# Side tiles of a graph kernel on SyncE: one in 14 quads in all three gather passes, their indices stored tile by tile, and a bias addition cut in four

## The chip, the cores and the metric

The kernel runs on one core of a Trainium2 chip. The time is that of one execution on the device in microseconds (us); the median of several executions is compared. The engines are TensorE (PE), VectorE (DVE), ScalarE (ACT), GpSimd (POOL) and SyncE (SP), which only issues transfers and waits.

## The reference

Four graph layers over 3125 nodes with 128 features and 100,000 edges, sorted by target. Each layer normalises its input and adds its result to it:

```python
h = relu(layernorm(x)); x = x + L0(h, edge_weight, src, dst)  # messages w*xw[src], summed by target, batch norm
h = relu(layernorm(x)); x = x + L1(h, src, dst, edge_type_8)  # hw[n, r] = h[n] @ weight[r];  sum of hw[src, rel]
h = relu(layernorm(x)); x = x + L2(h, edge_index, att)        # attention, 8 heads: alpha from x[src] and x[dst]
h = relu(layernorm(x)); x = x + L3(h, edge_index, edge_attr_32, ...)
    # scores = sum(Q[dst] * K[src]) * scale + (edge_features @ We + be); softmax by target; V[src]; @ Wo + bo
```

`be`, the vector of eight constants added to the edge scores of L3, is the bias of the change.

## The kernel before

Edges lie in 806 tiles of 128, four tiles to a quad: 202 quads, 0 to 201. After a first layer that scatters messages to memory there are three passes over all quads that gather one table row per edge: the **relation pass** (L1, rows of `rel_table` into `row_ring`, L921 on POOL), the **first attention pass** (L2, `gat_table` into `gat_ring`) and the **second** (L3, `kv_table` into `kv_ring`), both L936. A gathered tile costs POOL one indirect transfer. The rings hold 12 quads; POOL fills the slot of quad q when PE has summed quad q-12 (semaphore `agg`).

**Side tiles.** A few tiles are not POOL's. SP fetches their rows one by one: it loads 16 indices into registers from `side_rows` (`TENSOR_LOAD`), issues one transfer per index into one of the two halves of a buffer `beside` (the tile named `bn` in the trace), and when all 128 rows are there moves the tile into its slot of the ring with one more transfer, counted by `beside_out`. PE (relation pass) or DVE (attention) waits for that count at the tile's quad. In the relation pass, line 793 of the trace is the move into the ring, 788 the row transfers, and the tiles stand in the tuple `SIDE`: 32, 92, ... 752, one in 60 tiles (15 quads), 13 of them, the last in quad 188. SP runs through them in a plain loop, as fast as its waits allow:

```python
for i, t in enumerate(SIDE):
    if i >= 2: sp.wait_ge(beside_out[i % 2], 16 * (i // 2))
    for g in range(0, P, BODY):      # 8 groups: maybe load_keys, 16 indices, 16 row transfers
    sp.wait_ge(beside_in[i % 2], 16 * P * (i // 2 + 1))          # all 128 rows landed
    if t // QUAD >= QUADS: sp.wait_ge(agg, ...)                  # the ring's slot is free
    sp.dma_start(row_ring[:, t % SPAN, :], beside[:, i % 2, 0:F])
```

In the attention passes SP also has to load a transposed one-hot per quad (`turned_all[q]`, L663), into a ring of four, and side tiles are spread over quads: 8 rows behind each of 16 quads (`SIDE_STEPS`), indices for 16 rows every second quad. The move into the ring (L685) waits at L684 for `agg`. `SIDE_ATT` has 11 tiles, the last in quad 182.

**Dense quads.** In the relation pass 18 quads, every ninth from 40 to 193, take no gather: PE and DVE make their rows from the nodes. PE works at quad d in the nine quads before it: 25 blocks in five parts (L1517, quads d-9 to d-5), then after quads d-3 and d-2 the products with the eight relation matrices (L1525), for which DVE has to have made eight masks (L2241). SP loads the keys of each dense quad (`load_keys`, L696) from within the loop above, at a group that depends on the tile's number; the first waits for `parts_set`, which DVE signals when it has split the nodes in three parts.

**Around the relation pass.** `rel_table` is made block by block: PE multiplies (L1230), ACT and DVE each copy a half out of PSUM (L1131, L2140), SP stores it (L771). Then DVE makes flags for the attention, adds `be` to all scores (`V.tensor_tensor(sc_t, sc_t, rep(be[:], T), ALU.add)`, L2221), splits the nodes and starts on the dense quads. At the end, from quad 196 on, PE closes one bank of sums after each quad (L1345) and DVE adds it to X and normalises it (L2269 and after), in six parts; their products give `gat_table`, and the first gather of L2 follows.

**Indices of side tiles.** Three times (`side_store`, `side_load`) SP writes the indices of the next pass's side tiles to memory (`side_all`, L638), waits, and reads them back as rows (`side_rows`, L645).

Of the kernel before, what the change touches and what calls it, by code (L numbers as in the profile page):

```python
# [30 lines left out]
NB = -(-N // P)  # L31
# [10 lines left out]
BODY = 16  # L42
QUAD = 4
HALF = 8
T = -(-(E // P + 1 + NB) // BODY) * BODY
# [33 lines left out]
REL_BUFS = 7  # L79
SIDE_FROM, SIDE_STEPS = 5, 16  # L80
SIDE_ROWS = P // SIDE_STEPS
SIDE_ATT = tuple(QUAD * (SIDE_FROM + SIDE_STEPS * (i + 1) + 1) + QUAD - 1 for i in range(11))
SIDE_L0_FROM, SIDE_L0_LAG = 12, 4
SIDE_L0 = tuple(QUAD * (SIDE_L0_FROM - SIDE_L0_LAG + SIDE_STEPS * i) + QUAD - 1 for i in range(9))
OHT = 4
# [23 lines left out]
DENSE_STEP = 9  # L109
DENSE_FROM = END_AT + 12  # L110
DENSE = tuple(range(DENSE_FROM + DENSE_STEP, LAST_Q - 2, DENSE_STEP))
SIDE = tuple(t - (QUAD if t // QUAD in DENSE else 0) for t in range(32, T_REAL - 24, 60))
DENSE_TILES = tuple(QUAD * q + j for q in DENSE for j in range(QUAD))
DENSE_HOTS, WORK_MASKS = 6, 2
DENSE_PARTS = tuple(range(-(-NB * i // 5), -(-NB * (i + 1) // 5)) for i in range(5))
# [13 lines left out]
def gnn(nc, a, out):  # L129
    ctx = ExitStack()  # L130
    with ctx:
# [215 lines left out]
        def rep(ap, n):  # L347
            return ap.rearrange("p (o k) -> p o k", o=1).to_broadcast([ap.shape[0], n, ap.shape[1]])
# [247 lines left out]
        def _(sp):  # L596
# [34 lines left out]

            msgs_p = msgs.rearrange("(p t) w -> p (t w)", t=TM)

            def side_store(idx, tiles):

                k = len(tiles)
                with nc.allow_non_contiguous_dma("one index of each partition, for the rows of a tile"):
                    sp.dma_start(side_all[0:k, :].rearrange("i p -> p i"), idx[:, tiles[0]:tiles[-1] + 1:tiles[1] - tiles[0]])\  # L638
                        .then_inc(side_idx, 16)

            def side_load(tiles, n):

                k = len(tiles)
                sp.wait_ge(side_idx, 32 * n + 16)
                sp.dma_start(side_rows[0:k, :], side_all[0:k, :]).then_inc(side_idx, 16)  # L645

            def side_indices(idx, tiles, n):

                side_store(idx, tiles)
                side_load(tiles, n)  # L650
                sp.wait_ge(side_idx, 32 * n + 32)

            def load_turned(n, table, ring):

                at = at_beside[n]

                m = int(n)
                width = ring.shape[2]
                rows = ()
                for q in range(NQ_FULL):  # L660
                    if q >= OHT:
                        sp.wait_ge(got, at_got[n] + q - OHT + 1)
                    sp.dma_start(oht_ring[q % OHT], turned_all[q]).then_inc(msg_in[q % OHT], 16)  # L663
                    if q == SIDE_FROM:
                        for i in range(TABS):
                            sp.wait_ge(tab_out[i], 16 * tab_at[m][i])
                    i, k = divmod(q - SIDE_FROM, SIDE_STEPS)
                    if 0 <= i < len(SIDE_ATT):
                        if k == 0:
                            sp.wait_ge(beside_out[i % 2], 16 * (at[i % 2] + i // 2))  # L670
                        if k % 2 == 0:
                            _, rows = nc.values_load_multi_w_load_instructions(
                                side_rows[i:i + 1, SIDE_ROWS * k:SIDE_ROWS * (k + 2)], engines=[ENG.SP], min_val=0,
                                max_val=NB * P - 1,
                                skip_runtime_bounds_check_because="the indices point to rows of the table")
                        for j in range(SIDE_ROWS):
                            row = SIDE_ROWS * k + j
                            sp.dma_start(beside[row:row + 1, i % 2, 0:width],
                                         table[bass.ds(rows[SIDE_ROWS * (k % 2) + j], 1), :]).then_inc(beside_in[i % 2], 16)
# [44 lines left out]
            for i, q in enumerate(ORDER):  # L724
                if 0 <= i - NQ_FULL // 2 < len(DENSE):
                    k = i - NQ_FULL // 2
                    with nc.allow_non_contiguous_dma("the indices of four tiles, one after the other"):
                        sp.dma_start(dense_all[k].rearrange("(j p) -> p j", p=P),
                                     idx_b[:, QUAD * DENSE[k]:QUAD * DENSE[k] + QUAD]).then_inc(dense_out, 16)
                if i == 1:  # L730
                    sp.wait_ge(tiles_set, 1)
                    sp.wait_ge(gap_out, 16 * 2 * NB)
                    sp.wait_ge(tail_out, 32)
                    side_store(idx_a, SIDE_L0)
                if i == 4:
                    side_load(SIDE_L0, 0)
                if i == 7:
                    sp.wait_ge(side_idx, 32)
                if q < NQ_A:
                    scatter_beside(q)  # L740
                sp.wait_ge(oht_rdy, i + 1)
                sp.dma_start(turned_all[q], onehot_tq[:, i % TURNED, :, :].rearrange("p q c -> p (q c)"))\
                    .then_inc(msg_in[i % TURNED], 16)
                if q >= NQ_A:
                    j = q - NQ_A
                    sp.wait_ge(stage_rdy, j + 1)
                    sp.dma_start(late_msgs[j], stage[:, j % STAGES, :, :].rearrange("p s w -> p (s w)"))\
                        .then_inc(stage_out[j % STAGES], 16)
# [14 lines left out]
                    sp.wait_ge(msgs_done, 1)  # L763
                load_half(h * HALF, h % RING)

            side_indices(idx_b, SIDE, 1)

            for b in range(NB):
                sp.wait_ge(h_out, NB + b + 1)
# [25 lines left out]
            for k in keys:  # L795
                load_keys(k)

            side_indices(idx_a, SIDE_ATT, 2)

            for i, bs in enumerate(GAT_STORES):  # L800
                sp.wait_ge(h_out, 2 * NB + bs.stop)
# [795 lines left out]
        def _(dve):  # L1597
# [37 lines left out]
            def block_out(n, b, put):  # L1635

                dve.wait_ge(h_mm, n * NB + b + 1)
                put(b, pout(b)).then_inc(h_out, 1)
# [736 lines left out]
```

## Time and profile before

| | us |
|---|---|
| median of 3 runs (4463.62 to 4466.17) | 4464.51 |
| the profiled execution's own time | 4475.0 |
| its span | 4473.0 |
| relation pass, first gather to last gather's issue | 1401.7 to 2325.8 |
| first attention pass, the same | 2344.9 to 3344.3 |
| second attention pass, the same | 3412.9 to 4418.1 |

The profiled execution lies 10.5 us above the median; all positions below are in us from the start of its span. POOL is busy for 69% of the span, PE for 73%. SP is not counted as busy, since it only issues and waits: its time is read from its timeline and its list of waits.

### The profile page before, as it was taken

To read this page: it belongs to the slowest core of one execution; us is meant where nothing else is said; L and a number is where in the kernel's file an instruction comes from. 1 tells how busy PE (TensorE), PEld (TensorE's weight loads), DVE (VectorE), ACT (ScalarE), POOL (GpSimd) and SP (SyncE) were. 2 spreads that over 40 slices of the span, in tenths; PEclk is the share of its full clock that TensorE was granted. 3 is DMA by queue.
4 is the path that set the end of the run, shared out by engine and by line. 5 is a ranking of instruction groups with operands and counts; after the bars stand their busy time and mean duration, and the time that the engine had idled before them with its cause. 6 is when DMAs were issued, how large, how long until landed. Compare 5 with 4: busy or idle time off the path is not lost. (4 is left out here: it accounts for less than half of the span.)

```text
span 4473.0 us, 81819 instructions
## 1 busy us (share of the span) xinstructions
PE 3259.0 (73%) x18711; PEld 2707.3 (61%) x18711; DVE 2550.4 (57%) x6675; ACT 1506.1 (34%) x3935; POOL 3089.0 (69%) x3183
## 2 busy tenths in 40 slices
PE   5775544555956488888876888987986777777777
PEld 5765444545953356665656776876874666566665
DVE  8863333333743355455544555555556777777777
ACT  3221111110005334444443444444434444444442
POOL 1657777777723777777767777777763777777773
PEclk7577766777977699999976667567576888887888
DMA  4444367337933122222234444444433555555553
GB/s 132 184 127 137 134 120 120 135 131 248 377 126 142 50 62 62 62 60 61 62 73 109 112 110 113 112 110 114 111 92 110 161 158 164 157 163 165 159 162 89
DMA packets 288248, 567.87 MB, mean 127 GB/s; under 512 B 86169, under 2 KB 109627, under 8 KB 286590
## 3 DMA queue, kind: packets, MB, share of 16 engines
q0 software_dynamic: 114704, 268.05, 22.6%
q1 hardware_dynamic: 162708, 277.50, 19.9%
q10 hardware_dynamic: 10378, 17.13, 1.1%
q8 instruction: 176, 2.88, 0.3%
q14 instruction: 282, 2.31, 0.2%
HBM read 410.30 MB, written 150.02 MB: 125 GB/s over the span
## 5 line engine op out<-in xcount | busy, mean ns | idle before, releaser
L905 POOL DMA_INDIRECT msgs<-work,idx_a x797 | 766.6, 962 | 280.9 <-issue 232.1
L921 POOL DMA_INDIRECT work<-rel_table,idx_b x721 | 705.5, 979 | 357.5 <-issue 352.9
L936 POOL DMA_INDIRECT work<-kv_table,idx_a x795 | 764.1, 961 | 263.6 <-issue 259.4
L936 POOL DMA_INDIRECT work<-gat_table,idx_a x795 | 758.2, 954 | 260.3 <-issue 259.0
L1012 ACT ACTIVATE arena<-iota,dst_local 128x128 f32<-128x128 f32 x1616 | 513.9, 389 | 531.6 <-PE banks L1270 519.3
L1283 PE MATMUL banks<-work,arena 128*128 128x136 f32 x3232 | 647.6, 362 | 35.2 <-DVE work L1731 28.5
L1283 PEld LDWEIGHTS banks<-work,arena 128*128 128x128 f32 x3232 | 582.3, 261 | 104.0 <-issue 89.7
L1456 PE MATMUL banks<-nodes,work 128*128 x1616 | 320.5, 361 | 343.7 <-ACT work L1093 343.6
L1456 PEld LDWEIGHTS banks<-nodes,work 128*128 128x128 f32 x1616 | 281.9, 262 | 388.4 <-issue 388.1
L1141 ACT ACTIVATE arena<-iota,dst_local 128x128 f32<-128x128 f32 x808 | 257.4, 390 | 484.4 <-PE banks L1551 478.7
L1270 PE MATMUL banks<-nil 128*128 128x272 bf16 x1616 | 415.5, 349 | 0.0
L2077 DVE TENSOR_TENSOR work<-banks,arena 128x512 f32<-128x512 f32 x202 | 139.4, 690 | 483.0 <-PE banks L1456 474.6
L1093 ACT ACTIVATE work<-banks 128x512 f32<-128x512 f32 x202 | 120.4, 597 | 672.9 <-DMA turned_all<-work 639.3
L1551 PE MATMUL banks<-work,arena 128*128 128x128 f32 x1616 | 242.9, 300 | 135.3 <-DMA work<-rel_table,idx_b 98.7
L1551 PEld LDWEIGHTS banks<-work,arena 128*128 128x128 f32 x1616 | 226.2, 210 | 168.9 <-issue 155.7
L1719 DVE TENSOR_TENSOR acc<-acc,banks 128x544 f32 x404 | 286.0, 708 | 64.1 <-issue 35.8
L1517 PE MATMUL banks<-work 128*128 128x512 bf16 x900 | 277.5, 391 | 44.4 <-DVE work L2237 44.4
L1019 ACT ACTIVATE arena<-arena,ones 128x512 f32<-128x512 f32 x404 | 291.6, 722 | 13.1
L2237 DVE TENSOR_SCALAR work<-nodes,thr,node_no 128x512 bf16<-128x512 f32 x450 | 240.1, 562 | 71.2 <-PE banks L1517 53.2
L2285 DVE TENSOR_TENSOR work<-banks,work 128x32 f32<-128x32 f32 x202 | 38.6, 191 | 378.7 <-DMA work<-gat_table,idx_a 371.0
L1469 PE MATMUL banks<-work,arena 128*128 128x128 f32 x1680 | 196.6, 280 | 77.3 <-DVE arena L2098 74.8
L1469 PEld LDWEIGHTS banks<-work,arena 128*128 128x128 f32 x1680 | 193.7, 195 | 80.5 <-issue 80.4
(368 smaller groups left out, 5766.2 us busy)
## 6 DMA issues: line engine op xcount, KB each, us to landing
work<-msgs SPq DMA_DIRECT2D x105, 516.0 KB, 6.4
attr<-turned_all SPq DMA_DIRECT2D x204, 256.0 KB
turned_all<-work SPq DMA_DIRECT2D x202, 256.0 KB
w_rel<-turned_all SPq DMA_DIRECT2D x200, 256.0 KB
bn<-rel_table SPq DMA_DIRECT2D x1664, 0.5 KB
bn<-gat_table SPq DMA_DIRECT2D x1408, 0.5 KB
bn<-kv_table SPq DMA_DIRECT2D x1408, 1.0 KB
msgs<-bn SPq DMA_DIRECT2D x1152, 0.5 KB
```

Source lines behind the costliest of these rows:

```text
L905: nc.gpsimd.indirect_dma_start(msgs_all, bass.IndirectOffsetOnAxis(ap=idx_a[:, t:t + 1], axis=0), msg_ring[:, t % SPAN, :], None).then_inc ...
L921: nc.gpsimd.indirect_dma_start(row_ring[:, t % SPAN, :], None, rel_table, bass.IndirectOffsetOnAxis(ap=idx_b[:, t:t + 1], axis=0)).then_in ...
L936: nc.gpsimd.indirect_dma_start(ring[:, t % SPAN, :], None, table, bass.IndirectOffsetOnAxis(ap=idx_a[:, t:t + 1], axis=0)).then_inc(quad_d ...
L1012: ins = nc.scalar.activation(span_oh[:, q % QUADS, t % QUAD, :], iota[:, :], ACT.Abs, bias=dst_local[:, t:t + 1], scale=-1.0)
L1019: nc.scalar.activation(span_oh[:, q % QUADS, :, :], span_oh[:, q % QUADS, :, :], ACT.Relu, bias=ones[:, 0:1], scale=-1.0).then_inc(oh_rdy, 1)
L1270: ins = nc.tensor.matmul(sum_sets[:, at + 2 * h:at + 2 * h + 2, 0:F + HEADS], nil[:, 0:P], nil.rearrange("p (a w) -> p a w", a=2), start=f ...
L1283: nc.tensor.matmul(quad_sums[:, bass.ds(places[j], 1), :], span_oh[:, q % QUADS, j, :], sum_rows(QUAD * (q % QUADS) + j), start=False, sto ...
L1456: ins = nc.tensor.matmul(ps_got[i % DEEP][:, j, :], onehot_tq[:, i % TURNED, j, :], nodes[:, bass.ds(blocks[j], 1), :], start=True, stop=True)
L1469: ins = nc.tensor.matmul(block_sums[:, bass.ds(blocks[HALF * (h % 2) + j], 1), :], onehot[:, h % AHEAD, j, :], msg_seq[:, h % RING, j, 0:F ...
L1517: ins = nc.tensor.matmul(spare_bank, part[:, b, :], dense_hot[:, n % DENSE_HOTS, :], start=(b == 0 and i == 0), stop=(b == NB - 1 and i == 2))
L1551: ins = nc.tensor.matmul(block_sums[:, bass.ds(blocks[QUAD * (q % QUAD) + j], 1), :], rel_oh[:, q % REL_BUFS, j, :], row_ring[:, (QUAD * q ...
L1719: V.tensor_tensor(at, at, sum_sets[:, sum_set(q):sum_set(q) + QUAD, 0:F + HEADS], ALU.add)\
```

## The change

Side tiles come more often. In the relation pass one tile in 56 is a side tile (14 quads), moved by four where it would fall in a dense quad: 14 tiles, in quads 8, 22, 36, 50, ... 176, 190. In both attention passes a side tile takes 14 quads instead of 16, at 9 or 10 rows behind a quad: 13 tiles, the last in quad 188. The side tiles of the first layer stay at 9. As `SIDE` has no constant step any more, `side_store` writes each tile's indices with a transfer of its own, and a running count `side_sent` replaces the fixed numbers of the waits. The addition of `be` moves from before the dense quads to the making of `rel_table`, in four pieces behind four of DVE's copies.

```diff
-SIDE_ATT = tuple(QUAD * (SIDE_FROM + SIDE_STEPS * (i + 1) + 1) + QUAD - 1 for i in range(11))
+ATT_SIDE_STEPS = 14
+SIDE_ATT = tuple(QUAD * (SIDE_FROM + ATT_SIDE_STEPS * (i + 1) + 1) + QUAD - 1 for i in range(13))
...
-SIDE = tuple(t - (QUAD if t // QUAD in DENSE else 0) for t in range(32, T_REAL - 24, 60))
+SIDE = tuple(t - (QUAD if t // QUAD in DENSE else 0) for t in range(32, T_REAL - 24, 56))
...
             def side_store(idx, tiles):
+                with nc.allow_non_contiguous_dma("one index of each partition, for the rows of a tile"):
+                    for i, t in enumerate(tiles):
+                        sp.dma_start(side_all[i].rearrange("(p o) -> p o", o=1), idx[:, t:t + 1]).then_inc(side_idx, 16)
+                side_sent[0] += 16 * len(tiles)
...
-                    sp.dma_start(side_all[0:k, :].rearrange("i p -> p i"), idx[:, tiles[0]:tiles[-1] + 1:tiles[1] - tiles[0]])\
-                        .then_inc(side_idx, 16)
...
-                    i, k = divmod(q - SIDE_FROM, SIDE_STEPS)
+                    i, k = divmod(q - SIDE_FROM, ATT_SIDE_STEPS)
...
-                        for j in range(SIDE_ROWS):
-                            row = SIDE_ROWS * k + j
+                        for row in range(P * k // ATT_SIDE_STEPS, P * (k + 1) // ATT_SIDE_STEPS):
+                            if row % BODY == 0:
+                                _, rows = nc.values_load_multi_w_load_instructions(
+                                    side_rows[i:i + 1, row:row + BODY], engines=[ENG.SP], min_val=0,
...
             for b in range(made, NB):
                 block_out(1, b, rel_out)
+                i = b - made
+                if i < 4:
+                    ts = slice(i * (T // 4), (i + 1) * (T // 4))
+                    V.tensor_tensor(sc_t[:, ts, :], sc_t[:, ts, :], rep(be[:], T // 4), ALU.add)
...
-            V.tensor_tensor(sc_t, sc_t, rep(be[:], T), ALU.add)
```

On VectorE, the end of the making of `rel_table` and the start of the flags stood like this before (`work<-banks` is the copy of half a block; lines of the kernel before):

```order
L1622 RECIPROCAL col<-col 128x12
L1624 SCALAR_TENSOR_TENSOR col<-col 128x12
L2140 COPY work<-banks 128x512 x15
L2177 COPY arena<-acc 128x512 x2
L2183 TENSOR_TENSOR flags<-arena 128x4x127
```

The addition stood later, right ahead of the split of the nodes:

```order
L2198 MEMSET arena 8x1
L2201 TENSOR_SCALAR attr<-arena 8x816 x3
L2221 TENSOR_TENSOR scores<-scores,be 128x6528
L2251 CAST work<-nodes 128x640
L2254 TENSOR_TENSOR nodes<-nodes,work 128x640
```

Now the first place reads (line numbers of the changed kernel are a few higher):

```order
L1625 RECIPROCAL col<-col 128x12
L1627 SCALAR_TENSOR_TENSOR col<-col 128x12
L2143 COPY work<-banks 128x512
L2181 TENSOR_TENSOR scores<-scores,be 128x1632
L2143 COPY work<-banks 128x512
L2181 TENSOR_TENSOR scores<-scores,be 128x1632
L2143 COPY work<-banks 128x512
L2181 TENSOR_TENSOR scores<-scores,be 128x1632
L2143 COPY work<-banks 128x512
L2181 TENSOR_TENSOR scores<-scores,be 128x1632
L2143 COPY work<-banks 128x512 x11
L2184 COPY arena<-acc 128x512 x2
```

The four pieces stand behind the copies of blocks 10 to 13, and nothing stands between the link rows and the split of the nodes any more.

On SyncE, the end of the relation pass's side tiles, the indices for the attention and the stores of `gat_table` stood like this before:

```order
L788 DMA bn<-rel_table 1x128
L793 DMA work<-bn 128x128
L638 DMA side_all<-idx_a 128x11x1
L645 DMA side_rows<-side_all 11x128
L802 DMA gat_table<-acc 128x12x136
```

Now:

```order
L791 DMA bn<-rel_table 1x128
L796 DMA work<-bn 128x128
L641 DMA side_all<-idx_a 128x1 x13
L648 DMA side_rows<-side_all 13x128
L805 DMA gat_table<-acc 128x12x136
```

The move `work<-bn` is the fourteenth here and was the thirteenth; thirteen stores of 128 indices stand where one of 1408 stood.

## Rows read from the trace of the kernel before

**Rows 1.** The page, groups of instructions: line, tiles, count | busy, mean ns | idle before.

```profile
L905 POOL DMA_INDIRECT msgs<-work,idx_a x797 | 766.6, 962 | 280.9 <-issue 232.1
L921 POOL DMA_INDIRECT work<-rel_table,idx_b x721 | 705.5, 979 | 357.5 <-issue 352.9
```

**Rows 2.** Windows, POOL's gathers of the relation pass alone: busy (count), PE clock, DMA share.

```profile
1613.00:2326.00 713.00, 541.93 (x562) 0.92 0.24 61
```

**Rows 3.** Waits of SP, 1395 to 2340 us: total, times, longest; four of seven.

```profile
SPq L801 <- DVE s_dst L2266: 52.3, 1, 52.3
SPq L793 <- DMA bn<-rel_table: 12.9, 13, 1.2
SPq L645 <- DMA side_all<-idx_a: 10.9, 1, 10.9
SPq L696 <- DVE nodes L2256: 7.3, 1, 7.3
```

**Rows 4.** Timeline of SP in the relation pass: start, length, instruction.

```profile
1402.21 1.62 SPq L788 DMA_DIRECT2D bn<-rel_table  x4
...
1465.46 0.51 SPq L793 DMA_DIRECT2D work<-bn  x1
...
1604.78 0.50 SPq L793 DMA_DIRECT2D work<-bn  x1
...
2252.58 0.35 SPq L696 DMA_DIRECT2D nodes<-dense_all  x1
...
2270.03 0.50 SPq L793 DMA_DIRECT2D work<-bn  x1
```

**Rows 5.** Timeline of PE in the relation pass, [idle before <-releaser].

```profile
1467.88 2.07 PE L1551 MATMUL banks<-work,arena 128*128 128x128 f32 x8 [21.65 <-DMA work<-bn]
...
2283.12 3.47 PE L1551 MATMUL banks<-work,arena 128*128 128x128 f32 x16 [2.92 <-DMA work<-rel_table,idx_b]
...
2295.14 1.05 PE L1551 MATMUL banks<-work,arena 128*128 128x128 f32 x8
...
2307.93 0.63 PE L1345 MATMUL banks<-nil 128*128 128x512 bf16 x1
```

**Rows 6.** Timeline of DVE and POOL at the end of the relation pass.

```profile
2281.44 3.67 DVE L2241 SCALAR_TENSOR_TENSOR arena<-nodes,banks 128x512 f32<-128x512 f32 x6
...
2308.60 0.69 DVE L2269 TENSOR_TENSOR X<-X,banks 128x512 f32<-128x512 f32 x1 [12.57 <-PE banks L1345]
...
2327.47 0.69 DVE L2269 TENSOR_TENSOR X<-X,banks 128x512 f32<-128x512 f32 x1 [0.22 <-PE banks L1345]
...
2331.10 0.81 DVE L2269 TENSOR_TENSOR X<-X,banks 128x640 f32<-128x640 f32 x1
...
2344.87 0.94 POOL L936 DMA_INDIRECT work<-gat_table,idx_a  x1 [18.13 <-issue]
```

**Rows 7.** Timeline of DVE: a copy of `rel_table`, and the addition of `be`.

```profile
1379.09 0.69 DVE L2140 COPY work<-banks 128x512 f32<-128x512 f32 x1 [1.14 <-PE banks L1230]
...
1547.84 6.96 DVE L2221 TENSOR_TENSOR scores<-scores,be 128x6528 f32<-128x6528 f32 x1
```

**Rows 8.** Instructions of the index stores: duration ns min/median/max, first and last start.

```profile
L638 SPq DMA_DIRECT2D side_all<-idx_a x2: 379/752/1124, 247.7 to 2270.6; - x2
```

**Rows 9.** Waits of SP, 2340 to 4320 us (both attention passes).

```profile
SPq L684 <- PE banks L1270: 164.4, 22, 12.8
```

**Rows 10.** Timeline of SP and DVE in the first attention pass.

```profile
2443.99 0.50 SPq L685 DMA_DIRECT2D work<-bn  x1
...
2762.47 0.35 SPq L663 DMA_DIRECT2D w_rel<-turned_all  x1
...
2780.28 0.35 SPq L663 DMA_DIRECT2D w_rel<-turned_all  x1
...
3237.15 0.50 SPq L685 DMA_DIRECT2D work<-bn  x1
...
3253.90 0.19 DVE L2285 TENSOR_TENSOR work<-banks,work 128x32 f32<-128x32 f32 x1 [0.80 <-PE banks L1263]
```

More of the change, by code:

```diff
@@ L632, in _, with side_load, side_indices @@
             msgs_p = msgs.rearrange("(p t) w -> p (t w)", t=TM)
+            side_sent = [0]
             def side_store(idx, tiles):
-                k = len(tiles)
-                with nc.allow_non_contiguous_dma("one index of each partition, for the rows of a tile"):
-                    sp.dma_start(side_all[0:k, :].rearrange("i p -> p i"), idx[:, tiles[0]:tiles[-1] + 1:tiles[1] - tiles[0]])\
-                        .then_inc(side_idx, 16)
-            def side_load(tiles, n):
-                k = len(tiles)
-                sp.wait_ge(side_idx, 32 * n + 16)
+                with nc.allow_non_contiguous_dma("one index of each partition, for the rows of a tile"):
+                    for i, t in enumerate(tiles):
+                        sp.dma_start(side_all[i].rearrange("(p o) -> p o", o=1), idx[:, t:t + 1]).then_inc(side_idx, 16)
+                side_sent[0] += 16 * len(tiles)
+            def side_load(tiles):
+                k = len(tiles)
+                sp.wait_ge(side_idx, side_sent[0])
                 sp.dma_start(side_rows[0:k, :], side_all[0:k, :]).then_inc(side_idx, 16)
-            def side_indices(idx, tiles, n):
+                side_sent[0] += 16
+            def side_indices(idx, tiles):
                 side_store(idx, tiles)
-                side_load(tiles, n)
-                sp.wait_ge(side_idx, 32 * n + 32)
+                side_load(tiles)
+                sp.wait_ge(side_idx, side_sent[0])
             def load_turned(n, table, ring):
@@ L670, in load_turned @@
                             sp.wait_ge(beside_out[i % 2], 16 * (at[i % 2] + i // 2))
[L671 to L675, printed above, removed]
-                        for j in range(SIDE_ROWS):
-                            row = SIDE_ROWS * k + j
+                        for row in range(P * k // ATT_SIDE_STEPS, P * (k + 1) // ATT_SIDE_STEPS):
+                            if row % BODY == 0:
+                                _, rows = nc.values_load_multi_w_load_instructions(
+                                    side_rows[i:i + 1, row:row + BODY], engines=[ENG.SP], min_val=0,
+                                    max_val=NB * P - 1,
+                                    skip_runtime_bounds_check_because="the indices point to rows of the table")
                             sp.dma_start(beside[row:row + 1, i % 2, 0:width],
-                                         table[bass.ds(rows[SIDE_ROWS * (k % 2) + j], 1), :]).then_inc(beside_in[i % 2], 16)
+                                         table[bass.ds(rows[row % BODY], 1), :]).then_inc(beside_in[i % 2], 16)
                     if 0 <= i - 1 < len(SIDE_ATT) and k == 0:
@@ L735, in _ @@
                 if i == 4:
-                    side_load(SIDE_L0, 0)
+                    side_load(SIDE_L0)
                 if i == 7:
-                    sp.wait_ge(side_idx, 32)
+                    sp.wait_ge(side_idx, side_sent[0])
                 if q < NQ_A:
@@ L764, in _ @@
                 load_half(h * HALF, h % RING)
-            side_indices(idx_b, SIDE, 1)
+            side_indices(idx_b, SIDE)
             for b in range(NB):
@@ L796, in _ @@
                 load_keys(k)
-            side_indices(idx_a, SIDE_ATT, 2)
+            side_indices(idx_a, SIDE_ATT)
             for i, bs in enumerate(GAT_STORES):
```

## Prediction

> **What bounds the kernel now.** I read the groups of the page first, then POOL's gathers by windows, then SP's list of waits and its timeline. POOL's idle time before its gathers is put down almost wholly to issue, the fixed 0.3 us ahead of each, and not to another engine; the longest piece in the row of L921, 138 of 358 us, is the wait before the pass [rows 1]. From 1613 to 2326 us POOL issues 562 gathers in 713 us, 1.27 us each, without a break [rows 2]. So gathers set the pace, and a tile taken from POOL looks like 1.27 us won.
>
> But the relation pass has a second chain that is just as full: SP's. Its waits inside the pass are 12.9 us for the landing of the rows (13 times, about 1 us each) and 7.3 us once for `parts_set`; there is no row in which it waits for `agg` or for its buffer, which is what it would do if it ran ahead; the three rows not shown are waits on stores of tables, before and after [rows 3]. From its first row transfer at 1402.21 to its thirteenth move into the ring at 2270.03 it works through [rows 4]. The first tile took 63.25 us, the next two 139.32 with the 7.3 in them, so 66.0 each; the last ten 66.53 each (2270.03 - 1604.78, by ten). PE, paced by POOL, needs 15 quads for about the same. A quad costs POOL 4 gathers, less side tile and dense quads: 15 quads are 60 - 1 - 6.7 = 52.3 gathers, 66.4 us at 1.27. Two chains of 66.5 and 66.4 us run side by side.
>
> In the attention passes SP has room: 22 times it waits at L684 for PE to free the ring's slot, 164.4 us together, 7.5 us a tile [rows 9].
>
> **The change, part by part. Relation pass.** Fourteen quads are 56 - 1 - 6.2 = 48.8 gathers, 61.9 us for POOL. SP's work for a tile stays: 128 row transfers, 8 loads of indices, one move. So SP needs 66.5 us where POOL needs 61.9, and there are 14 such tiles. The fourteenth is for quad 190, and PE waits for it by name.
>
> When does it come? SP's start depends on the last store of `rel_table`, and there the pieces of the bias stand: 6.96 / 4 = 1.74 us each [rows 7]. A copy takes 0.69 and DVE then idles 1.14 in steady state [rows 7], so a piece costs 0.6 more than its gap. The four stand where the pipeline is still filling, and PE is two blocks ahead: below nothing is lost, above four pieces in full, 7 us. I take 0.3, near the lower end, since a lag of 4 x 0.6 = 2.4 us meets two buffers of blocks and 1.14 us of idle time per block behind it. The removal at the old place gives back 6.96 us before `parts_set`, which SP waited 7.3 us for; I let the wait go. Then: 1402.2 + 0.3 + 63.3 + 2 x 66.0 + 11 x 66.5 = 2329.6. From move to PE's use took 2.4 us when PE was waiting (1465.46 to 1467.88) [rows 4, 5]. PE starts quad 190 at 2332.0.
>
> Before, it started it at 2284.9: the row of 16 matmuls at 2283.12 holds quads 189 and 190, and the 64 products of the last dense quad follow quads 190 and 191 [rows 5]. That is 47.1 us late. What comes back: POOL has by then gathered all that is left, as the ring lets it run 12 quads ahead and the pass ends with 201. Back to back, PE needs from quad 190 to the end of quad 192 with the last dense products 11.3 us (2284.85 to 2296.19), then four quads of 1.05, then 0.6 to close the first bank [rows 5]: 16.1, where 23.7 went by (2284.9 to 2308.60 [rows 6]). DVE starts its first part 39.6 us late.
>
> One more thing is late: the masks of the last dense quad. Its keys were loaded at 2252.58 [rows 4], its masks were ready 32.5 us later, at 2285.11 [rows 6], just in time. Now SP loads these keys at the sixth of eight groups of the fourteenth tile, that is five groups of 8 us behind the thirteenth move, about 2263 + 41 = 2304; masks at 2336.2, 3.9 after they are wanted. So 43.5.
>
> DVE's six parts took 22.5 us from first to last start (2308.60 to 2331.10), paced by POOL; the last step, with nothing to wait for, took 3.6 (2327.47 to 2331.10) [rows 6]. Five steps of 3.8 give back 3.5. From the last part to the first gather of L2, 13.8 us, stays. The relation pass thus ends 40.0 us late.
>
> **Stores of indices.** One store was issued in 0.38 to 1.12 us [rows 8], and SP then waited 10.9 for its landing [rows 3]. Thirteen or fourteen take 5 to 16 us to issue and carry as many elements in all. After the relation pass SP would be through at 2329.6 + 16 + 10.9 + some 3 us for the load, at most 2360; the first store of `gat_table`, for which it waited 52.3 us [rows 3], is wanted near 2375. The other two stores also stand ahead of waits. For the first layer's nine I bound the cost by 0 and 9 x 0.38 = 3.4 us and take 0, since POOL there is held by issue alone [rows 1]. If the cover after the relation pass were gone, the price would be those 16 us.
>
> **Attention.** Each pass saves two gathers of 1.26 us (79.3 us from move to move, ten periods from 2443.99 to 3237.15, for 63 gathers [rows 10]), 5.0 together. SP: four quads with 32 rows took 17.81 us (2762.47 to 2780.28 [rows 10]), so 71.2 for 128 rows with 16 loads of the one-hot, and 0.8 less with 14, plus 0.5 for the move; without its hiccups I put it near 70.5. POOL needs 55 x 1.26 = 69.2. SP loses 1.3 us a tile, 16 us over twelve. Its lead: the move at 3237.15 is 16.8 us ahead of the score that needs it (3253.90 [rows 10]), and some 5 of these go to landing and PE's product. The lead of 11.5 is used up near the end, and POOL's ring hides the rest. I take 2 us of loss in all, between 0 and, with SP as the only bound, 32. Attention: -3.
>
> **Sum.** 40 - 3 = +37 on the profiled execution's 4475.0, so 4512; on the median, which is 10.5 lower, **4501.5 us**.
>
> **The rivals.** *SP is not the bound (faster).* If SP's 66.5 us are not its own work but follow POOL or the transfers' engines, a tile would take 62 us with 14 quads, and five gathers fewer would show: 4464.5 - 6.3 = 4458. For it: 66.5 and 66.4 are suspiciously equal. Against it: the list of waits, and the same 128 rows in attention, where the quads are other ones, at nearly the same cost. It decides at a period of 62.8 us or less (1465.5 + 13 x 62.8 + 2.4 = 2284). Chance 0.05.
>
> *No change.* If the transfer engines were what gathers wait for, it would not matter who issues them, and the time would stay at 4464.5. Against it: they are busy for 0.24 of the relation pass [rows 2]. Chance 0.03. The Trainium skill, "DMA: Bandwidth & Descriptors", section "Issuing engines are not separate DMA queues", says that transfers of all issuers share the same engines and that a second issuer saves only the issuer's own time, usually a small thing. By that rule the change would win nothing; the share of 0.24 says that here issue is the whole cost, on POOL as on SP.
>
> *SP bounds attention too.* With no catch-up after its last tile each pass loses what SP loses beyond its lead: at 2.5 us a tile 30 - 11.5 = 18, so 2 x (18 - 2.5) = +31 in place of -3: 4536. The lead of 11.5 us and POOL's 12 quads speak against it. Chance 0.07.
>
> *PE stays slow behind its wait.* After a wait PE's eight matmuls took 2.07 us, a clock of half speed, where they take 1.05 at full [rows 5]. If it ran so from quad 190 to 196, seven quads cost 7 us more and the dense products about as much: 4515. But behind a wait of 2.92 us the next two quads took 3.47 together, and then 1.05 came back [rows 5]. The skill's page "TensorE: Matmul & The Clock Gate", Part 1, has the array at half rate after idling until it has been kept busy again; by the rule this case is likelier than by the row. Chance 0.12.
>
> **How the numbers follow.** My forecast has 0.73. Its own range: the period of a tile 66.0 to 66.9 (+-5), the pieces 0 to 7, the masks 0 to 4, attention -5 to +8: 4490 to 4515. With the slow PE, the range for 8 in 10 is 4488 to 4525; outside it lie the faster rival, no change, and attention bound by SP. A difference under 0.2% (9 us) can hardly be told from none here. Faster 0.05, same 0.03, slower 0.92.
>
> **What would show it.** Right: SP's moves of the relation pass still 66 us apart, fourteen of them; PE waiting at `bn` in most of the later side tiles, longest at quad 190; POOL stopped by `agg` or done long before PE; the first gather of L2 near 2385; both attention passes within a few us of a thousand; no wait for `parts_set`. Wrong: a period near 62 us; or a first gather of L2 before 2350; or attention passes longer by 10 us and more, with PE or DVE waiting for the one-hots. What would make me wrong above all is a limit on the rows that I have not seen, one that eases when POOL gathers less.

## The result, and the profile after

The changed kernel takes **4512.2 us** (median of 4 runs, 4510.54 to 4513.83) against 4465.34 of the kernel before beside it (4 runs, 4463.62 to 4469.23): a ratio of **1.0104**, 95% interval [1.0086, 1.0121]. It is slower by 1%, as forecast, and the time lies 10.7 us above the 4501.5 of the forecast, inside its range. The profiled execution took 4511.84 us, with a span of 4510.0. Three executions of the runs below were far slower than the others of their kernel (13543.65 us with attention alone changed, 4597.39 and 4802.75 of the kernel before); they are in the medians, but not in the ratios.

Lines of the changed kernel are about three higher than before: L796 moves a side tile into the ring, L699 loads keys, L924 gathers in the relation pass, L1554 sums a quad on PE, L1520 makes a dense quad's rows, L2247 makes its masks, L2275 adds a part to X. 

The page's groups of POOL's gathers, for [rows 1]: count, busy time, mean ns, idle time.

```profile
L924 POOL DMA_INDIRECT work<-rel_table,idx_b x720 | 694.3, 964 | 386.7 <-issue 361.5
L939 POOL DMA_INDIRECT work<-gat_table,idx_a x793 | 757.1, 955 | 288.1 <-issue 285.4
L939 POOL DMA_INDIRECT work<-kv_table,idx_a x793 | 761.6, 960 | 263.1 <-issue 260.4
```

POOL's gathers in the window of [rows 2] (busy time and count, granted clock of PE, DMA share, GB/s):

```profile
1613.00:2326.00 713.00, 522.01 (x544) 0.91 0.23 59
```

POOL has one gather fewer to do in the relation pass, and yet did 544 in the stretch in which it did 562 before. Its idle time grew by 29 us, most of it since the ring holds it: its waits for PE's sums in this pass were 4.6 us before and are now

```profile
POOL work L924 <- PE banks L1554: 25.1, 17, 8.5
```

SP's waits in the relation pass of the changed kernel, 1395 to 2390 us (total, times, longest), for [rows 3]:

```profile
SPq L804 <- DVE s_dst L2272: 29.9, 1, 29.9
SPq L796 <- DMA bn<-rel_table: 15.4, 14, 1.4
SPq L648 <- DMA side_all<-idx_a: 9.5, 1, 9.5
SPq L805 <- DVE s_dst L2272: 4.7, 1, 4.7
```

SP's timeline, for [rows 4]: the first move, the third, the thirteenth, the last load of keys, the fourteenth move.

```profile
1467.28 0.51 SPq L796 DMA_DIRECT2D work<-bn  x1
...
1599.26 0.50 SPq L796 DMA_DIRECT2D work<-bn  x1
...
2266.22 0.50 SPq L796 DMA_DIRECT2D work<-bn  x1
...
2307.23 0.36 SPq L699 DMA_DIRECT2D nodes<-dense_all  x1
...
2332.58 0.50 SPq L796 DMA_DIRECT2D work<-bn  x1
```

Fourteen moves, 66.6 us apart (865.3 us by 13 periods); the wait for the split of the nodes has gone, none for `agg` has come. SP is never idle in the pass, except for the landing of its rows.

PE's waits from 1460 to 2360 us, first of the kernel before:

```profile
PE banks L1551 <- DMA work<-rel_table,idx_b: 73.8, 31, 9.0
PE banks L1517 <- DVE work L2237: 44.4, 18, 7.0
PE banks L1523 <- DVE arena L2241: 35.1, 15, 3.2
PE banks L1551 <- DMA work<-bn: 32.3, 2, 21.7
```

and of the changed kernel:

```profile
PE banks L1520 <- DVE work L2243: 92.9, 18, 11.8
PE banks L1526 <- DVE arena L2247: 57.1, 18, 3.2
PE banks L1554 <- DMA work<-bn: 38.8, 2, 21.6
```

PE's wait for POOL's gathers has fallen out of the top (it is 31.9 us now). In its place stand waits for DVE's work on the dense quads. The wait for side tiles (`bn`) has hardly grown: two times, as before. DVE for its part waits for the keys of the dense quads, in the same stretch of the kernel before and of the changed one:

```profile
DVE work L2227 <- DMA nodes<-dense_all: 25.0, 8, 5.8
DVE work L2233 <- DMA nodes<-dense_all: 72.6, 14, 10.8
```

At the end of the pass, PE's timeline (for [rows 5]):

```profile
2313.24 1.01 PE L1520 MATMUL banks<-work 128*128 128x512 bf16 x2 [4.99 <-DVE work L2243]
...
2335.14 1.95 PE L1554 MATMUL banks<-work,arena 128*128 128x128 f32 x16
2340.27 0.39 PE L1526 MATMUL banks<-nil 128*128 128x512 bf16 x1 [3.18 <-DVE arena L2247]
...
2350.38 4.08 PE L1554 MATMUL banks<-work,arena 128*128 128x128 f32 x32
```

and DVE and POOL (for [rows 6]):

```profile
2310.67 0.44 DVE L2233 TENSOR_SCALAR work<-nodes 128x512 int32<-128x512 int32 x1 [3.81 <-DMA nodes<-dense_all]
...
2335.34 1.29 DVE L2247 SCALAR_TENSOR_TENSOR work<-nodes,banks 128x512 f32<-128x512 f32 x2 [4.15 <-PE banks L1520]
2336.55 3.67 DVE L2247 SCALAR_TENSOR_TENSOR arena<-nodes,banks 128x512 f32<-128x512 f32 x6
...
2356.03 0.69 DVE L2275 TENSOR_TENSOR X<-X,banks 128x512 f32<-128x512 f32 x1 [4.76 <-PE banks L1348]
...
2375.08 0.82 DVE L2275 TENSOR_TENSOR X<-X,banks 128x640 f32<-128x640 f32 x1 [1.18 <-PE banks L1348]
...
2388.83 0.94 POOL L939 DMA_INDIRECT work<-gat_table,idx_a  x1 [46.64 <-issue]
```

The row at 2335.14 holds quads 189 and 190; PE doesn't wait ahead of it. It is late because DVE read the last keys only at 2310.67, after a wait for the transfer that SP issued at 2307.23. From these keys the path goes over DVE's first work for the dense quad, PE's five dense parts and the masks to the products. SP's chain does set the end of the pass, but over another wire than the forecast named.

In attention, SP's waits from 2390 to 4460 us (for [rows 9]), and PE's in the same stretch:

```profile
SPq L667 <- PE banks L1266: 104.8, 54, 7.4
...
SPq L687 <- PE banks L1273: 13.7, 2, 7.9
```

```profile
PE banks L1266 <- DMA w_rel<-turned_all: 115.6, 67, 3.9
...
PE banks L1266 <- DMA attr<-turned_all: 63.1, 46, 3.8
```

Of SP's room at the moves, 164.4 us in 22 waits before, 13.7 us are left, and PE now waits for one-hots 113 times, where it had no such wait before.

Positions of all profiled runs, from the first gather of each pass (us; "relation" is from its first gather to the first gather of attention, "attention" from there to the end of the span):

| run | first gather | relation | attention | span |
|---|---|---|---|---|
| before | 1401.7 | 943.2 | 2128.1 | 4473.0 |
| before, again | 1396.7 | 942.5 | 2124.7 | 4463.9 |
| changed | 1403.4 | 985.5 | 2121.2 | 4510.0 |
| changed, again | 1402.4 | 985.4 | 2124.8 | 4512.7 |
| relation as before (60 tiles) | 1401.6 | 939.0 | 2128.0 | 4468.6 |
| the same, attention every 15 quads | 1399.2 | 938.7 | 2124.3 | 4462.1 |
| one side tile in 58 | 1405.7 | 951.8 | 2128.0 | 4485.5 |
| without the 14th tile | 1401.8 | 975.8 | 2124.7 | 4502.3 |
| half of SP's rows | 1406.0 | 937.4 | 2120.9 | 4464.2 |
| keys earlier | 1399.2 | 995.6 | 2121.5 | 4516.3 |
| keys earlier from the third on | 1404.5 | 978.2 | 2128.2 | 4511.0 |
| bias at its old place | 1400.4 | 983.1 | 2125.0 | 4508.5 |
| attention every 16 quads | 1398.8 | 984.7 | 2124.9 | 4508.4 |
| attention every 14 quads alone | 1400.2 | 945.3 | 2128.7 | 4474.2 |

The relation column repeats to 1 us where a kernel ran twice; the first gather and the attention column move by up to 5 and 3.6 us without any edit. So the change's effect is the relation column: +42.6 us (means of two).

### The profile page after: what moved, and what is told of

Its sections match the earlier page's. It is cut to its first block and busy times, and to the rows that moved or that the text cites. A ratio compares the mean times of both kernels' runs of the same rounds, so it can differ in the third digit from the quotient of the medians.

```text
span 4510.0 us, 83820 instructions
## 1 busy us (share of the span) xinstructions
PE 3242.7 (72%) x18711; PEld 2695.1 (60%) x18711; DVE 2557.3 (57%) x6678; ACT 1503.7 (33%) x3935; POOL 3074.4 (68%) x3178
## 5 line engine op out<-in xcount | busy, mean ns | idle before, releaser
L924 POOL DMA_INDIRECT work<-rel_table,idx_b x720 | 694.3, 964 | 386.7 <-issue 361.5
L1286 PE MATMUL banks<-work,arena 128*128 128x136 f32 x3232 | 631.7, 356 | 35.0 <-DVE work L1734 24.8
L1286 PEld LDWEIGHTS banks<-work,arena 128*128 128x128 f32 x3232 | 573.5, 257 | 90.6 <-issue 76.0
L1520 PE MATMUL banks<-work 128*128 128x512 bf16 x900 | 288.3, 404 | 92.9 <-DVE work L2243 92.9
L1554 PE MATMUL banks<-work,arena 128*128 128x128 f32 x1616 | 235.3, 295 | 98.5 <-DMA work<-rel_table,idx_b 58.0
L1554 PEld LDWEIGHTS banks<-work,arena 128*128 128x128 f32 x1616 | 221.9, 207 | 127.5 <-issue 114.4
L1472 PEld LDWEIGHTS banks<-work,arena 128*128 128x128 f32 x1680 | 195.5, 197 | 79.3 <-issue 78.9
L1266 PE MATMUL banks<-nodes,w_rel 128*128 x800 | 133.6, 318 | 138.2 <-DVE arena L2353 71.2
```

Of the source, the lines that this page charges most:

```text
L924: nc.gpsimd.indirect_dma_start(row_ring[:, t % SPAN, :], None, rel_table, bass.IndirectOffsetOnAxis(ap=idx_b[:, t:t + 1], axis=0)).then_in ...
L1286: nc.tensor.matmul(quad_sums[:, bass.ds(places[j], 1), :], span_oh[:, q % QUADS, j, :], sum_rows(QUAD * (q % QUADS) + j), start=False, sto ...
L1472: ins = nc.tensor.matmul(block_sums[:, bass.ds(blocks[HALF * (h % 2) + j], 1), :], onehot[:, h % AHEAD, j, :], msg_seq[:, h % RING, j, 0:F ...
L1520: ins = nc.tensor.matmul(spare_bank, part[:, b, :], dense_hot[:, n % DENSE_HOTS, :], start=(b == 0 and i == 0), stop=(b == NB - 1 and i == 2))
L1554: ins = nc.tensor.matmul(block_sums[:, bass.ds(blocks[QUAD * (q % QUAD) + j], 1), :], rel_oh[:, q % REL_BUFS, j, :], row_ring[:, (QUAD * q ...
```

## The experiments

The kernels of one group ran on one chip with the kernel before, whose medians there were 4468.7, 4467.8 and 4474.1 us; compare ratios across groups.

**The kernel before, again** (first group).

> The kernel before, unchanged, profiled a second time: the first profiled execution took 4475.0 us, 10 us over the median of the timed ones, and the sum of the prediction stands on it. If that profile was a chance slow one, this one is near 4465 us and shows in which stage the 10 us lay. If the profile itself costs 10 us, it is near 4475 again.

Measured: 4465.92 us in its profiled execution, span 4463.9. The profile from which the forecast was made (4475.0) lay 9.1 us above this one: 5.0 in the work ahead of the relation pass, 0.7 in it, 3.4 in attention. The program is the same, so these 9 us are no cost of the kernel: 22 of 23 executions of it on the chip of this run took 4464.6 to 4475.7 us.

**Relation pass as before, the rest of the change kept.**

```diff
-SIDE = tuple(t - (QUAD if t // QUAD in DENSE else 0) for t in range(32, T_REAL - 24, 56))
+SIDE = tuple(t - (QUAD if t // QUAD in DENSE else 0) for t in range(32, T_REAL - 24, 60))
```

> The changed kernel with the relation pass's side tiles every 60 tiles again (13 of them); attention at 14 quads, indices tile by tile and the bias in pieces stay. Theory (SyncE's chain of 14 tiles of 66.4 us in the relation pass is the whole loss): SyncE's thirteenth move back near 2264 to 2270 us, first gather of the first attention pass within 3 us of 2345, and the rest as in the changed kernel, 3 to 7 us faster than before: ratio 0.9985 to 0.9995. Rival (SyncE as the bound of the attention passes costs a good part of it): ratio over 1.002.

Measured: 4466.59 us (12 runs), ratio 0.9992 [0.9984, 1.0001]. All that the change loses hangs on the spacing of the relation pass's side tiles; bias, stores of indices and attention together are worth nothing that the total time can show. SP's wait for the split has gone here too:

```profile
SPq L699 <- DVE nodes L2262: 0.4, 1, 0.4
```

Its moves from the third on come 7 us earlier than in the first profile of before, and the relation pass is 4 us shorter. The run "Attention every 14 quads alone" below differs from this one only in the place of the bias: there SP waits 6.6 us for the split and the relation stretch is 945.3 us, against 939.0 here. So at 60 tiles the moved addition does shorten the pass, by 4 to 6 us in the traces; the total times (ratios 0.9992 and 1.0002) have intervals that overlap.

**Half of SP's rows.** In the relation pass's 14 side tiles every second row is not fetched, so its output is not the layer's; POOL, PE and DVE have the same work.

```diff
-                    for j in range(BODY):
+                    for j in range(0, BODY, 2):
```

> The changed kernel, but SyncE fetches only every second row of each side tile of the relation pass (64 of 128 transfers; the other rows of these 14 tiles hold old data). Theory (SyncE's own issue of 128 rows sets the 66.4 us): a tile then needs some 39 us of SyncE, it runs ahead and waits for agg, moves come every 62 us at GpSimd's pace, first gather of the first attention pass at 2338 to 2345 us, ratio to the kernel before 0.997 to 1.000. Rival (the 66 us follow something else, the pass's pace or the transfer engines): moves stay 66 us apart, ratio 1.009 to 1.011.

Measured: 4464.9 us, ratio 0.9995 [0.9985, 1.0004]; relation stretch 937.4. SP's waits:

```profile
SPq L796 <- PE banks L1555: 216.1, 10, 29.1
SPq L805 <- DVE s_dst L2273: 89.7, 1, 89.7
```

Now SP runs ahead and waits for `agg`, 216 us in 10 moves, and the whole loss is gone. So SP's own issue of rows is the cause, not POOL's and not the ring. It also shows what the denser tiles could have won at best with a free SP. Against the kernel with 60 tiles and the same place of the bias (939.0, and 938.7 in the run with attention every 15 quads) 937.4 is some 1.5 us less, about the one gather that is saved; the rest of the way from 942.5 and 943.2 comes with the moved addition.

**Keys earlier.** The keys of each dense quad are loaded three groups earlier in SP's loop.

```diff
-if keys and DENSE[keys[0]] - 2 * DENSE_STEP <= t // QUAD - 2 * QUADS + 2 * g // BODY:
+if keys and DENSE[keys[0]] - 2 * DENSE_STEP - 6 <= t // QUAD - 2 * QUADS + 2 * g // BODY:
```

> The changed kernel, with the keys of each dense quad loaded three groups of 16 rows (24 us) earlier in SyncE's loop. Theory (SyncE's chain as a whole is late; the keys are only one of two wires on which it reaches TensorE): TensorE then waits at the side tiles (for bn) instead of at the dense quads, the fourteenth move stays near 2333 us, and at most the 4 to 6 us of late masks come back: ratio to the kernel before 1.009 to 1.0105. Rival (the late keys alone hold the pass up, the side tiles would be in time): most of the 44 us comes back, ratio 1.000 to 1.003.

Measured: 4521.62 us, ratio 1.0122 [1.0107, 1.0137]. PE's waits:

```profile
PE banks L1554 <- DMA work<-bn: 135.8, 14, 24.5
...
PE banks L1520 <- DVE work L2243: 19.6, 16, 3.7
```

and SP's:

```profile
SPq L699 <- DVE nodes L2262: 17.7, 1, 17.7
```

The wait changes its name: PE now waits for side tiles 14 times, as the forecast had it (though for 8.6 us at quad 190, which is not the longest). The kernel is no faster, since SP meets the split of the nodes 17.7 us too early and its fourteenth move comes 10.7 us later. That mixes two effects, so the next run parts them.

**Keys earlier from the third on** (third group).

```diff
-if keys and DENSE[keys[0]] - 2 * DENSE_STEP <= t // QUAD - 2 * QUADS + 2 * g // BODY:
+if keys and DENSE[keys[0]] - 2 * DENSE_STEP - (6 if keys[0] >= 2 else 0) <= t // QUAD - 2 * QUADS + 2 * g // BODY:
```

> The changed kernel with the keys of the dense quads, from the third on, loaded three groups (some 24 us) earlier in SP's loop; the first two stay where they are, so that SP doesn't wait for the split of the nodes. If the late keys only name the wait and SP's rows set the time, PE waits for the side tiles instead, the fourteenth move stays at 2330 to 2334 and only the last dense quad's masks, now in time, give back 4 to 5 us: first attention gather 2383 to 2385, time 4506 to 4509. Rival: the keys themselves are what the relation pass waits for, then most of the 47 us comes back: 4475 to 4490.

Measured: 4514.1 us, ratio 1.0087 [1.0072, 1.0103], the changed kernel beside it 1.0088. PE's waits:

```profile
PE banks L1554 <- DMA work<-bn: 97.3, 12, 21.7
...
PE banks L1520 <- DVE work L2243: 35.9, 16, 11.2
```

SP's fourteenth move is issued at 2331.8, as without the edit, and the first attention gather comes 50.9 us behind it in place of 56.2. So the late keys cost about 5 us in the trace (the relation column falls by 7.3, of which 1.9 lie ahead of that move). The total time shows none of it: the attention column happens to be at its upper value in this profile, and the gain stays unconfirmed by the median. The rival, by which the keys hold back most of the 47 us, is out: they only decide at which wait PE meets SP's lag.

**Without the fourteenth tile** (second group).

```diff
-SIDE = tuple(t - (QUAD if t // QUAD in DENSE else 0) for t in range(32, T_REAL - 24, 56))
+SIDE = tuple(t - (QUAD if t // QUAD in DENSE else 0) for t in range(32, T_REAL - 60, 56))
```

> The changed kernel without its fourteenth side tile of the relation pass (the last one is in quad 176; quad 190 is gathered by POOL whole; the keys of the last dense quad, which hung on that tile, are loaded behind the loop). If the loss is a lag that grows by 4 to 5 us with each tile of SP's and is paid once, at the last tile, then taking one tile away gives back a whole tile less what POOL catches up: quad 176 is reached about 66 us earlier than quad 190 was, 14 quads ahead of it, so PE is still 38 to 42 us late there, and from there POOL, which is already full, lets PE catch up at PE's own pace, 1.05 us a quad, up to the ring's 12 quads: 4470 to 4485, 30 to 40 us below the changed kernel. Rival: the late keys and masks of the dense quads alone hold PE back (they hang on the same chain but not on the tile's rows), then leaving the last tile's rows out changes little: 4500 to 4512.

Measured: 4511.05 us (4504.39 to 4516.24), ratio 1.0097 [1.0082, 1.0112]; relation stretch 975.8, 9.6 less than the changed kernel's. The profiled execution is the fastest of its four, so the median does not confirm the 9.6. My 30 to 40 us are not there; the time is where the rival put it, but its reason (keys) has been excluded above. What I had overlooked is how slowly PE catches up. PE starts the first part of the dense quads 184 and 193, nine quads apart, in this run at

```profile
2268.82 0.59 PE L1520 MATMUL banks<-work 128*128 128x512 bf16 x2 [1.10 <-DVE work L2243]
...
2305.78 0.59 PE L1520 MATMUL banks<-work 128*128 128x512 bf16 x2 [1.10 <-DVE work L2243]
```

and with 60 tiles, where POOL sets the pace, at

```profile
2211.92 1.01 PE L1520 MATMUL banks<-work 128*128 128x512 bf16 x2 [2.13 <-DVE work L2243]
...
2252.55 1.01 PE L1520 MATMUL banks<-work 128*128 128x512 bf16 x2 [3.53 <-DVE work L2243]
```

Nine quads with a dense one take PE 37.0 us at its best (with no side tile or gather to wait for) and 40.6 at POOL's pace. At quad 176 PE was already 55.6 us behind the kernel with 60 tiles (2272.2 against 2216.6), with only thirteen tiles fetched; in the 26 quads that were left it got back 18.6 of them (the first attention gather is 37.0 us later). The lag is made over the whole pass, and the fourteenth tile adds at most those 9.6 us to what can't be recovered.

**One side tile in 58** (third group): 13 tiles, the last in quad 182.

```diff
-SIDE = tuple(t - (QUAD if t // QUAD in DENSE else 0) for t in range(32, T_REAL - 24, 56))
+SIDE = tuple(t - (QUAD if t // QUAD in DENSE else 0) for t in range(32, T_REAL - 24, 58))
```

> The changed kernel with the relation pass's side tiles every 58 tiles: 13 of them, the last in quad 182. If what counts is how late SP's last move is against POOL's pace and how few quads are left to catch up in, the thirteenth move comes at about 2264, PE reaches quad 182 some 26 us later than with 60 tiles (2242), and in the 20 quads that are left it gets back 0.7 us each, as the kernel without the fourteenth tile did (18.6 us in 26 quads): first attention gather 10 to 16 us later, time 4476 to 4484. Rival: only the fourteenth tile costs anything, then 13 tiles are free wherever they stand: 4464 to 4468.

Measured: 4480.88 us, ratio 1.0015 [1.0006, 1.0024]; relation stretch 951.8, 12.8 more than with 60. As many tiles as before, two tiles closer: the loss is there, between the two. The spacing against SP's 66.5 us for a tile costs without any fourteenth tile. (PE starts quad 182 at 2274.9, 32.9 us later than with 60, 4.1 of them from a later start of the pass; the 28.8 fall to 12.8 in 20 quads.)

**Bias at its old place** (second group).

```diff
-                i = b - made
-                if i < 4:
-                    ts = slice(i * (T // 4), (i + 1) * (T // 4))
-                    V.tensor_tensor(sc_t[:, ts, :], sc_t[:, ts, :], rep(be[:], T // 4), ALU.add)
...
+            V.tensor_tensor(sc_t, sc_t, rep(be[:], T), ALU.add)
```

> The changed kernel with the whole bias addition at its old place, ahead of the split of the nodes. If the removal there took 7 us out of SP's chain (the wait for the split nodes), SP waits 7 us there again, all moves behind it come 6 to 7 us later, and the kernel takes 5 to 7 us more than the changed one, less about 1 us that the four pieces cost where they stand now: 4516 to 4519. Rival: the wait was never in the chain, since its lead is eaten up elsewhere: no difference, 4510 to 4513.

Measured: 4510.75 us, ratio 1.0098 [1.0085, 1.0111]: the rival. With the addition back, SP waits for the split

```profile
SPq L699 <- DVE nodes L2259: 0.5, 1, 0.5
```

and no longer 7.3 us: with 14 quads its third tile stands in quad 36, not 38, so the rule that places the first keys fires a group (8 us) later. At 14 quads the wait goes away with the spacing, and the moved addition has nothing left to save.

**Attention every 16 quads** (second group).

```diff
-ATT_SIDE_STEPS = 14
-SIDE_ATT = tuple(QUAD * (SIDE_FROM + ATT_SIDE_STEPS * (i + 1) + 1) + QUAD - 1 for i in range(13))
+ATT_SIDE_STEPS = 16
+SIDE_ATT = tuple(QUAD * (SIDE_FROM + ATT_SIDE_STEPS * (i + 1) + 1) + QUAD - 1 for i in range(11))
```

> The changed kernel with attention's side tiles every 16 quads, 11 of them, as before; relation pass as changed. If the two passes gained about 3 us by the change, the stretch from the first attention gather to the end is 2124 to 2128 in place of 2121, and the time 4514 to 4518. Rival: SP at its limit in attention costs what the two gathers save, then the stretch stays at 2121 to 2122 and the time at 4512. SP waits at the moves for PE again, some 150 us in 22 waits, in both cases.

Measured: 4513.02 us, ratio 1.0101 [1.0088, 1.0114], attention 2124.9; the changed kernel had 2121.2 and 2124.8. No difference that can be told.

**Attention every 14 quads alone** (third group): the changed kernel with `SIDE` at 60 and the bias at its old place.

> The kernel before with the denser side tiles in the attention passes alone (every 14 quads, 13 tiles, indices stored tile by tile); relation pass and bias addition as before. If four gathers fewer save 5 us and SP's lag costs 2, the time is 3 us under that of before, 4461 to 4465, and the moves stand 70.5 us apart. Rival: what the gathers save is lost to SP, no difference: 4465 to 4469. SP waits about 7 us for the split of the nodes, as in the kernel before.

Measured: 4478.23 us beside 4474.11, ratio 1.0002 [0.9993, 1.0012]: the rival, no difference. SP's room at the moves is gone here as well:

```profile
SPq L687 <- PE banks L1273: 12.9, 3, 6.5
```

**Relation every 60 tiles, attention every 15 quads** (second group): the version that leaves SP some room everywhere.

> The changed kernel with the relation pass's side tiles every 60 tiles as before, and attention's every 15 quads, 12 of them: SP's 71 us for a tile then stand against 74.3 us of POOL's (59 gathers of 1.26). If SP as the bound costs attention something at 14 quads, this one takes as long as or less than the same kernel at 14 quads: a stretch from the first attention gather to the end of 2119 to 2121, 4463 to 4466. Rival: the lead and POOL's ring hide all of SP's lag at 14 quads; then one gather fewer is saved in each pass, the stretch is 2.5 us longer than there, 2123 to 2124, and the time 4467 to 4469.

Measured: 4463.8 us, ratio 0.9992 [0.9982, 1.0002]. The attention column, 2124.3, is where the rival put it, so the time, which is lower than the rival had it, doesn't come from attention; the relation stretch is 938.7, 4 us under that of before, as with 60 tiles above. No version here is shown to be faster than the kernel before.

**The changed kernel, again** (third group).

> The changed kernel itself once more, beside these: 4510 to 4514, with the stretch from the first attention gather to the end at 2121 to 2125. If its first time was chance, something else.

Measured: 4514.9 us, ratio 1.0088 [1.0073, 1.0104], relation stretch 985.4.

## Why the forecast came out slower, and where its steps missed

- **SP's chain, 66.5 us a tile against POOL's 61.9: right.** 66.6 measured, over thirteen periods. With that the rivals by which the time falls or stays are out. The runs with half the rows and with 60 and 58 tiles show it from three sides. SP's fourteenth move was put at 2329.6 (the sum comes to that with 66.53 a tile; with 66.5, as written, to 2329.3) and came at 2332.6, of which 1.4 is a later start of the pass.
- **PE waits for the fourteenth side tile by name: wrong.** It waits at the masks and first parts of the dense quads, whose keys SP issues between the same rows. I had seen these keys (2304 forecast, 2307.2 measured) but only as an addition at the last dense quad; DVE waits for them at 14 of the 18, 72.6 us together (8 and 25.0 before). The end of the pass came out near the forecast because both wires hang on one chain: quad 190 at 2336 for 2332.0, DVE's first part at 2356.0 for 2352.1, the first attention gather at 2388.8 for 2384.9. The two runs with earlier keys move the wait from one to the other.
- **What comes back after quad 190: right in sum.** The forecast let PE's first closed bank come 7.6 us less late than quad 190, the masks take 3.9 of that and DVE's parts return 3.5. Against the forecast the kernel is 4.0 us late at quad 190 and 3.9 at DVE's first part and at the gather, so nothing else was lost. Inside, two misses cancel. From quad 190 to the masks' products 2.7 us more went by than before and not 3.9, as PE had taken up the masks of before only 1.3 us after they were ready; behind that 6.5 came back and not 7.6. Nor do the masks wait for the keys themselves: DVE makes them from PE's own last part (its row at 2335.34 waits 4.15 us for PE), and PE waits 3.2 us for them at every dense quad. That the fourteenth tile is where the time is lost was wrong: without it the trace gets 9.6 us back, and the loss at quad 176 was already there.
- **The wait for the split of the nodes vanishes: right in effect, wrong in reason.** At 14 quads the spacing moved the first keys, and the bias edit gave nothing (a relation stretch of 983.1 with the addition back, 985.5 with the pieces). At 60 tiles it is the bias edit that takes the wait away, for 4 to 6 us of the relation stretch.
- **The pieces of the bias, 0.3 us: too small.** Each took 1.85 us, not 1.74, and from the copy of block 10 to the first relation gather 31.6 to 31.9 us went by in four kernels with the pieces, 31.2 and 30.0 in the two runs of before. But the two other kernels without the pieces took 30.4 (attention alone) and 32.0 (bias at its old place), so a price of some 1 us, inside the bounds 0 to 7, is not clear of chance.

```profile
1374.60 1.85 DVE L2181 TENSOR_TENSOR scores<-scores,be 128x1632 f32<-128x1632 f32 x1
```

- **Stores of indices hidden: right.** SP is back at its wait for the first store of `gat_table` 29.9 us early.
- **Attention -3: not there.** In ten profiles with 14 quads the column averages 2125.1, in the three with 16 quads 2125.9, each with a spread of some 8 and 3 us; alone on the kernel before, the edit measures 1.0002. If the gathers saved their 5 us, the term of 2 us for SP's lag would have to be about 4 to 5; no run measures it by itself. Its lead is used up (13.7 us of waits left) and PE waits for one-hots, as the rival of SP as the bound had it, but without its 31 us. Why two gathers fewer in each pass save nothing, although POOL hardly waits for another engine there (5.2 us for PE in both passes), is open.
- **Sum: +37 on the profiled execution, and its time of 4512 came to 4511.84; but by luck, through two errors that cancel.** The first attention gather came 3.9 later than forecast, and attention was 6.9 shorter than in that one profile, where 3 were forecast. And the step from there to the median (minus 10.5) was wrong: the second profile of before shows those 10 us to be a matter of one execution, not a cost that the changed kernel's median would be free of. Against the median before, the change costs 46.9 us.
- **PE slow behind its wait: excluded.** Windows of PE (busy time and count, granted clock, DMA share, GB/s), after the 4.99 us wait at 2313.24 and after that part:

```profile
2313.20:2317.00 3.80, 3.76 (x9) 0.50 0.20 53
2318.00:2330.00 12.00, 12.00 (x69) 1.00 0.18 47
```

The clock falls to its lower level (1.2 GHz) behind the wait and is at 2.4 again in the next parts, and from 2350.38 four quads take 4.08 us. The Trainium skill, "TensorE: Matmul & The Clock Gate", Part 1, has the array at half rate after idling until it is kept busy again; the rows agree. Ahead of quad 190 the dense parts kept PE busy, so the rival had nothing to slow down there.

## What to carry to other kernels

When work moves from the bounding engine to a helper that shows no waits, compare their periods first: here 66.5 us of issue for every 61.9 us of the pace, and the difference adds up tile by tile until the pass ends. What a lag costs at the end depends on how fast the consumer can catch up (here 37.0 us for what takes 40.6 at pace), not on the last item alone. The engine that waits names the last wire, not the cause: move the named wait, and see whether the total follows.

## What the runs showed that was not expected

Executions differ by several us ahead of the relation pass, where the program is the same but for the pieces of the bias and the stores of nine tiles' indices (first gather 1396.7 to 1406.0; 5.0 between two of the same kernel), and in attention by steps: the column lies near 2121, 2125 or 2128, whatever the edit. It is the sum of two stretches with two lengths each: from the first gather of the first attention pass to that of the second some 1065 or 1068 us (both in the kernel before and in the changed one), and from there to the end some 1056 or 1060. The three profiles with 16 quads have only the longer of the last two, and five of the ten with 14 quads the shorter; whether that is a gain, these few can't tell. A single profile should not be set against a median of others when 10 us matter; the stretch of the one pass that was edited repeats far better (942.5 and 943.2, 985.5 and 985.4).
